# Sampling: the pick axis as broadcast column planes compared on VectorE, and line matmuls ahead of the spread in each step

### What does this kernel compute?

```python
off = conv2d(x, W_ref, pad=1) + b_ref                       # x: 32 x 16 x 64 x 64
off = off.transpose(0, 2, 3, 1).reshape(B, Hh, Ww, Cc, 4, 2)
offs = concatenate([off, zeros, 2.0 - off], axis=-2)        # 9 places
coords = offs + base                                        # base: pixel / (size - 1), in 0..1
...
ix = ((xn + 1.0) * Ww - 1.0) * 0.5
x0 = floor(ix); wx = ix - x0                                # the same for iy, y0, wy
samp = g(y0, x0) * (1 - wy) * (1 - wx) + g(y0, x0 + 1) * (1 - wy) * wx \
     + g(y0 + 1, x0) * wy * (1 - wx) + g(y0 + 1, x0 + 1) * wy * wx   # g is 0 outside
out = einsum('bhwck,ck->bhwc', samp, W_ws) + b_ws
return out.transpose(0, 3, 1, 2) + x
```

### Which lines change?

Only one axis, the line axis, still goes through the spread. Two tiles (a double: 512 pixels of the first half of a field's rows and 512 of the second) are spread by two matmuls with all 128 output lanes, and ACT evicts them as two tiles of 512 columns. For the other axis the offset stage now computes, beside the distance, the column pair in which the pixel falls: it rounds the place to an even column and to an odd one (`picks`) and keeps the share between both (`shares`). Picks go to HBM and come back for each pair and field with every value broadcast to 32 partitions; DVE compares them with the partition's column number and multiplies by the line product (`is_equal`, `mult`). The image's columns are reordered into even and odd ones by POOL. After the fold DVE multiplies by the shares, one 128x128x512 matmul adds the two parities of each pixel (the join, in the centre step of the next pair), and DVE multiplies by a mask made of the signs, which tells offset from mirrored values. PE's order in a step is line matmuls, spread of three steps ahead, fold. smp_t has three single banks, smp_line two pairs of banks. The offset stage stores three planes of one axis, picks, signs, shares and edges.

```diff
@@ offset_planes, VectorE
-                dve.tensor_tensor(rest[n % RING][:], dist[n % RING][:], out[slot(n)][:, 0:SIDES:PARTS, cols(n)],
-                                  ALU.subtract).then_inc(rest_done, 1)
+                dve.tensor_tensor(rest[s][:], across_dist[s][:], out[slot(n)][:, 0, cols(n)], ALU.subtract).then_inc(rest_done, 1)
+
+            def even(n):
+                dve.wait_ge(rounded_done, n + 1)
+                dve.tensor_scalar(out[slot(n)][:, PICKS_AT, cols(n)], rounded[n % 2][:], -WHOLE, None, ALU.add
+                                  ).then_inc(even_done, 1)
...
+                dve.scalar_tensor_tensor(apart[s][:], out[slot(n)][:, PICKS_AT, cols(n)], -2.0, at[s][:], ALU.mult, ALU.add
+                                         ).then_inc(apart_done, 1)
...
+            def odd(n):
+                dve.wait_ge(apart_done, n + 1)
+                dve.scalar_tensor_tensor(out[slot(n)][:, PICKS_AT + 1, cols(n)], apart[n % 2][:], 0.0,
+                                         out[slot(n)][:, PICKS_AT, cols(n)], ALU.is_ge, ALU.add).then_inc(odd_done, 1)
@@ Ready: what is loaded for each pair
-        return [(self.coords[m][row:row + DATA, :], planes[first:first + PARTS, b, c * FIELD + m, :])
-                for row, first in ((0, PARTS), (XROW, 0))]
+        return [(self.coords[m][h * XROW:h * XROW + DATA, :], at.planes[:, h, b, c * FIELD + m]) for h in range(SPANS)]
+    def picks_of(self, q, m, at):
+        b, c = images(q)
+        return [(self.picks[m][:, i, :], at.picks[b.start + i, c * FIELD + m].rearrange("h t x -> (h t) x").unsqueeze(1)
+                 .broadcast_to([SPANS * PARITIES, SIDE // PARITIES, SPAN_PIX])) for i in range(PAIR)]
@@ sample_and_weigh, TensorE: the spread
-                for half in range(2):
-                    pe.matmul(t[half * SIDE:(half + 1) * SIDE, 0, :], spread[0:XROW, 0, half * SIDE:(half + 1) * SIDE],
-                              pixels[0:XROW, at * n:(at + 1) * n], start=True, stop=True)
-                for half in range(2):
-                    k = at - i + half
-                    last = pe.matmul(t[half * SIDE:(half + 1) * SIDE, 1, :], spread[XROW:FULL, 0, i * SIDE:(i + 1) * SIDE],
-                                     pixels[XROW:FULL, k * n:(k + 1) * n], start=True, stop=True)
+                    for half, t in enumerate((a, b)):
+                        rows = slice(half * XROW, (half + 1) * XROW)
+                        last = pe.matmul(t[:], spread[rows, 0, :], pixels[rows, :, j * n:(j + 1) * n], start=True, stop=True)
@@ sample_and_weigh, TensorE: the line matmuls of a double
-                            n, rhs = COLS, across(step - 1 + half, slice(0, COLS), i)
-                        last = pe.matmul(line[half * SIDE:(half + 1) * SIDE, 0:n], image[slot][i * SIDE:(i + 1) * SIDE, :], rhs,
-                                         start=True, stop=True)
+                            last = pe.matmul(lines[i][half * SIDE:(half + 1) * SIDE, :], columns[slot][d, :], by[d, half, :],
+                                             start=True, stop=True)
+            def join_step(q, line):
+                pe.wait_ge(product_done, q + 1)
+                return pe.matmul(line[:], gather[:], product[:], start=True, stop=True)
@@ sample_and_weigh, TensorE: the order of a step
                 for p in range(STEPS):
+                    line_step(q, slot, p, before, unit)
                     if p + AHEAD < STEPS:
                         spread_step(q, slot, p + AHEAD)
                     elif after:
                         spread_step(q + 1, 1 - slot, p + AHEAD - STEPS)
-                    if p in LINE_STEPS:
-                        line_step(q, slot, p, unit)
-                    if p == 1 and before:
-                        fold_step(q - 1, GROUPS - 1)
...
+                    if tile not in (EDGE, CENTRE) and tile % 2 and tile > 1:
+                        fold_step(q, tile // 2 - 1)
@@ sample_and_weigh: sizes
-        AHEAD = 6
-        AWAY_RING, X_RING, LINE_RING = 10, 6, 3
+        AHEAD = 3
+        T_BANKS, AWAY_RING, NEAR_RING, LINES = 3, 4, 4, 2
-        t_ps = [ps(f"t{s}", [FULL, 2, COLS]) for s in range(2)]
-        line_ps = [ps(f"line{s}", [FULL, COLS]) for s in range(LINE_RING)]
+        t_ps = [ps(f"t{s}", [FULL, COLS]) for s in range(T_BANKS)]
+        line_ps = [[ps(f"line{s}{i}", [FULL, COLS]) for i in range(PAIR)] for s in range(LINES)]
@@ sample_and_weigh, ScalarE
-                act.activation(away[step % AWAY_RING][:, :, 0:n], t_ps[s][:, :, 0:n], ACT.Abs, scale=ONE).then_inc(away_done, 1)
+                for half, t in enumerate((a, b)):
+                    act.activation(to[:, half, :], t[:], ACT.Abs, scale=ONE).then_inc(away_done, 1)
@@ sample_and_weigh, VectorE: the pick, and what follows the fold
-                dve.scalar_tensor_tensor(to, by, ONE, line, ALU.subtract, ALU.mult).then_inc(picked_done, 1)
+                    dve.scalar_tensor_tensor(
+                        picked[(PAIR * tile + i) % (2 * GROUP)][:].rearrange("p (r x) -> p r x", r=PHASES),
+                        picks[m][:, i, :].rearrange("p (r x) -> p r x", r=PHASES)[:, :, j * n:(j + 1) * n], column[:, 0:1],
+                        lines[i][:].rearrange("p (r x) -> p r x", r=PHASES), ALU.is_equal, ALU.mult).then_inc(picked_done, 1)
...
+                dve.tensor_tensor(product[:], value_ps[:], share[slot][:], ALU.mult).then_inc(product_done, 1)
...
+                dve.tensor_tensor(value[slot][:].rearrange("p (g r w) -> p r g w", **per),
+                                  line[:].rearrange("p (r g w) -> p r g w", **per),
+                                  mask[:].rearrange("p (r g w) -> p r g w", **per), ALU.mult).then_inc(done, 1)
@@ sample_and_weigh, GpSimd
+                pool.tensor_copy(columns[slot][:].rearrange("p (t k) -> p t k", t=PARITIES),
+                                 image[slot][:].rearrange("p (k t) -> p t k", t=PARITIES)).then_inc(columns_done, 1)
...
+                pool.tensor_scalar(mask[:], sign[slot][:], kind[:, 0:1], 0.5, ALU.mult, ALU.add).then_inc(mask_done, 1)
```

More of the change, by code:

```diff
@@ L1226, in _ @@
                     pe.wait_ge(x_loaded[s], (g // IN_SLOTS + 1) * 32)
[L1228 removed]
+                since(pe, across_done, n - RING + 1)
                 for axis in range(2):
@@ L1333, in _, with edge, part2 @@
                                         ).then_inc(strips_loaded, 16)
[L1334 to L1337, removed]
-                pool.wait_ge(rest_done, n + 1)
-                pool.tensor_tensor(out[slot(n)][:, 1:SIDES:PARTS, cols(n)], rest[n % RING][:],
-                                   zero[:].unsqueeze(2).broadcast_to([FULL, 2, COLS]), ALU.add).then_inc(part2_done, 1)
+            for t, value in ready.cleared:
+                pool.memset(t, value).then_inc(cleared, 1)
+            def edge(g):
+                n = g * UNITS
+                s, o, line = n % 2, edge_out[g % SLOTS], slice(0, SIDE)
+                dist = pick_dist[s][:, line]
+                pool.wait_ge(first_dist_done, g + 1)
+                pool.tensor_scalar(o[:, 0, :], dist, 0.0, None, ALU.add).then_inc(edge_link, 1)
+                pool.wait_ge(edge_link, g * 3 + 1)
+                pool.tensor_tensor(edge_rest[:], dist, o[:, 0, :], ALU.subtract).then_inc(edge_link, 1)
+                pool.wait_ge(edge_link, g * 3 + 2)
+                pool.tensor_scalar(o[:, 1, :], edge_rest[:], 0.0, None, ALU.add).then_inc(edge_link, 1)
+                pool.wait_ge(edge_link, g * 3 + 3)
+                pool.tensor_tensor(o[:, 2, :], edge_rest[:], o[:, 1, :], ALU.subtract).then_inc(edge_done, 1)
+            def part2(n):
+                pool.wait_ge(rest_done, n + 1)
+                pool.tensor_scalar(out[slot(n)][:, 1, cols(n)], rest[n % 2][:], 0.0, None, ALU.add).then_inc(part2_done, 1)
+            for n in range(TOTAL + 1):
+                if n:
+                    part2(n - 1)
+                if n < TOTAL and n % UNITS == 0:
+                    edge(n // UNITS)
 PAIR = 2
@@ L1458, in sample_and_weigh @@
         FULL = nc.NUM_PARTITIONS
-        coords, edge_coords, spread, fold, fold_edge, centre_w, image = (
-            ready.coords, ready.edge_coords, ready.spread, ready.fold, ready.fold_edge, ready.centre_w, ready.image)
-        side, sums, w_all, b_col, ident = ready.side, ready.sums, ready.w_all, ready.b_col, ready.ident
+        coords, picks, edge_coords, spread, fold, fold_edge, centre_w, image = (
+            ready.coords, ready.picks, ready.edge_coords, ready.spread, ready.fold, ready.fold_edge, ready.centre_w, ready.image)
+        gather, column, share, sign, kind = ready.gather, ready.column, ready.share, ready.sign, ready.kind
+        sums, w_all, b_col, ident = ready.sums, ready.w_all, ready.b_col, ready.ident
         mixed_image = ready.mixed_image
@@ L1677, in line_step @@
-            def line_step(q, slot, p, unit):
-                tile, first, step = SEQ[p], bank(q, p), q * STEPS + p
```

(123 more changed lines are left out.)

491 lines of the change are left out of this document (282 added, 209 removed).

### Where does the old version spend its time?

How to read it: one execution, slowest core, us unless ns; L and a number is a source line. 1 busy time by engine, 2 the same in 40 slices (tenths; PEclk the granted TensorE clock), 3 DMA queues, 4 the chain that set the end, 5 groups by cost and what they waited for, 6 DMA issues and landing times. The chain is left out here.

```text
span 3451.8 us, 48327 instructions; the slowest of 8 cores (3397.7 to 3451.8 us)
## 1 busy us (share of the span) xinstructions
PE 2664.4 (77%) x18320; PEld 1271.0 (37%) x18320; DVE 1432.1 (41%) x2408; ACT 1344.2 (39%) x1768; POOL 884.4 (26%) x1256
## 2 busy tenths in 40 slices
PE   3899999969899944444443628888888888888869
PEld 2688888858544411121111102222222222222212
DVE  8356655646010010000003235555555566666642
ACT  7222122221122200000000217777777777777740
POOL 3111111110000000000001224555555555555532
PEclk9999999979988977676776869999999999999989
DMA  3111011154586877878877980000000011111111
GB/s 98 32 47 34 32 34 34 56 166 139 136 267 236 271 164 156 142 140 140 129 131 80 176 166 17 21 22 22 21 22 22 26 30 29 34 29 29 30 43 51
DMA packets 257502, 298.13 MB, mean 86 GB/s; under 512 B 118020, under 2 KB 180504, under 8 KB 252632
## 3 DMA queue, kind: packets, MB, share of 16 engines
q1 hardware_dynamic: 194296, 185.75, 21.7%
q10 hardware_dynamic: 55808, 87.04, 12.9%
q0 software_dynamic: 7168, 22.26, 2.0%
HBM read 237.28 MB, written 53.50 MB: 84 GB/s over the span
## 5 line engine op out<-in xcount | busy, mean ns | idle before, releaser
L1759 ACT ACTIVATE smp_away<-smp_t 128x1024 int32<-128x1024 f32 (+1 forms) x1056 | 984.6, 1017 | 280.3 <-PE smp_t L1669 255.2
L1770 DVE SCALAR_TENSOR_TENSOR smp_picked<-smp_away,smp_line 128x512 f32<-128x512 int32 x1024 | 657.7, 684 | 518.3 <-PE smp_line L1703 518.3
L1858 POOL TENSOR_SCALAR smp_near<-smp_away 128x512 f32<-128x512 int32 (+1 forms) x1056 | 637.4, 612 | 608.9 <-PE smp_line L1703 502.3
L1703 PE MATMUL smp_line<-smp_near,ready_image 64*64 64x512 f32 (+1 forms) x4352 | 547.5, 575 | 24.2 <-DVE smp_picked L1770 24.2
L1665 PE MATMUL smp_t<-ready_coords,ready_spread 64*64 64x512 bf16 x2048 | 367.6, 395 | 148.2 <-ACT smp_away L1759 104.5
L1669 PE MATMUL smp_t<-ready_coords,ready_spread 64*64 64x512 bf16 x2048 | 367.6, 395 | 0.0
L294 PE MATMUL att_proj<-feats_coarse,att_w_coarse 128*128 128x512 f32 x768 | 306.3, 399 | 16.9 <-POOL att_w_fine L480 16.9
L1665 PEld LDWEIGHTS smp_t<-ready_coords,ready_spread 64*64 64x64 bf16 x2048 | 92.7, 104 | 604.1 <-ACT smp_away L1759 538.6
L296 PE MATMUL att_proj<-feats_fine,att_w_coarse 128*128 128x512 f32 x768 | 300.4, 391 | 0.0
L295 PE MATMUL att_proj<-feats_coarse,att_w_fine 128*128 128x512 f32 x768 | 299.9, 391 | 0.0
L1253 ACT ACTIVATE off_sign<-off_raw,off_bias 128x64 bf16<-128x64 f32 x8 | 2.5, 314 | 749.0 <-PE off_raw L1232 641.3
(11 more groups left out here) (202 smaller groups left out, 2794.8 us busy)
## 6 DMA issues: line engine op xcount, KB each, us to landing
win_slots<-in_Wv_w_dram SPq DMA_DIRECT2D x64, 1024.0 KB
exp_w<-in_Wout_w_dram ACTq DMA_DIRECT2D x16, 2048.0 KB
window_w<-in_Wout_w_dram ACTq DMA_DIRECT2D x14, 2048.0 KB
planes<-off_out ACTq DMA_DIRECT2D x8, 1536.0 KB, 15.7
ready_coords<-planes SPq DMA_DIRECT2D x256, 48.0 KB
attended<-exp_y SPq DMA_DIRECT2D x128, 66.0 KB, 17.7
off_x_in<-attended SPq DMA_DIRECT2D x8, 1056.0 KB
ln_x<-in_tokens_dram SPq DMA_DIRECT2D x16, 512.0 KB
```

The lines of the kernel that those rows point to most:

```text
L1703: last = pe.matmul(line[half * SIDE:(half + 1) * SIDE, 0:n], image[slot][i * SIDE:(i + 1) * SIDE, :], rhs, start=True, stop=True)
L1759: act.activation(away[step % AWAY_RING][:, :, 0:n], t_ps[s][:, :, 0:n], ACT.Abs, scale=ONE).then_inc(away_done, 1)
L1770: dve.scalar_tensor_tensor(to, by, ONE, line, ALU.subtract, ALU.mult).then_inc(picked_done, 1)
L1858: pool.tensor_scalar(near[w % X_RING][:, 0:n], away[step % AWAY_RING][:, 0, 0:n], -1.0 / ONE, 1.0, ALU.mult, ALU.add).then_inc(weight_done, 1)
```

### How fast was the old version?

| | |
|---|---|
| time, median of 3 runs | 3484.11 us (3445.29 to 3567.19) |
| time of the profiled execution | 3453.59 us |
| its span, slowest core | 3451.8 us (cores 3397.7 to 3451.8) |
| PE / PEld busy | 2664.4 us (77%) / 1271.0 us (37%) |
| DVE / ACT / POOL busy | 1432.1 (41%) / 1344.2 (39%) / 884.4 us (26%) |
| first and last line matmul of the sampling stage | at 2080.0 and 3332.8 us |
| ACT smp_t to smp_away, 128x1024 | 1056 times, 984.6 us busy, 280.3 us idle before, released by PE smp_t |
| DVE smp_line to smp_picked, 128x512 | 1024 times, 657.7 us busy, 518.3 us idle before, released by PE smp_line |
| POOL smp_away to smp_near, 128x512 | 1056 times, 637.4 us busy, 612 ns each |
| DMA moved over the span | 298.13 MB, mean 86 GB/s |

### What was predicted before the run?

The prediction took TensorE as the sampling stage's limit, about 3.6 us per two doubles instead of 4.65: -265 us, +45 us for join and edge fold, +20 us for first picks, net -200 us, about 3245 us, between 3175 and 3360.

### Did it help?

The kernel now needs 14.8% more time.

The changed kernel took 3979.43 us (median of 10 runs, 3958.38 to 4122.06) against 3515.21 us for the kernel before (10 runs beside it): a ratio of 1.148, with a 95% interval of 1.143 to 1.153. The forecast was 3245 us.

The account below looks back on a forecast made before the run.

Parts of the forecast that it names:

- up to 271 GB/s, and these packets are of 4 KB, so I give that little weight: Sampling stage, broadcast picks of 4.2 MB per pair: other slices moved up to 271 GB/s, so slow feeding was thought unlikely.
- The number of the rival, 3900 us: Sampling stage: picks cannot be fed, 78 GB/s, 54 us a pair instead of 39, about 3900 us; chance of slower 0.04.
- The starting point: Whole kernel: the time before, not stated in the prediction, from which net -200 us gives about 3245 us.
- The limit of the engines: Sampling stage: TensorE becomes the limit at about 3.6 us for two doubles instead of 4.65, -265 us over 256 periods.
- the join and edge folds: Sampling stage, new work per pair: join and edge fold beside the centre step, some 1.5 us, +45 us in all.
- The start of the stage: Start of the sampling stage: the first pair must wait for 4 MB of picks, +20 us.
- The clock: Sampling stage: a granted clock of 0.85 with TensorE fully busy would take back half of the gain, 3350 us.
- The price of a pick: VectorE, sampling stage: four picks, 4 x 0.68 = 2.7 us, with a compare instead of a subtract.
- The order, line matmuls first: TensorE, sampling stage: with lines first and spreads three steps ahead nothing should stall it; no separate size given.

### Why was the prediction wrong?

The forecast was 3245 us, between 3175 and 3360, with a chance of 0.90 for faster. The kernel took 3979 us, 15% more than before (3515 us).

The main cause: each load of picks names its source as 4 rows x 32 copies x 2048 pixels, and a load with 4 as the outermost dimension of its source kept only four of the sixteen DMA engines busy (exactly four packets were in flight 74% of the time). The sampling stage moved a flat 97 GB/s at a DMA share of 0.26, and a pair's 5.2 MB took 53.5 us, where its computing takes 32.2. With the same bytes named so that the outermost dimension is 32 (below: the loads mended), the kernel took 3438.16 us; with 2, 5262.15 us; without the loads of the picks after the first pair, 3332.8 us. The Trainium skill, DMA: Bandwidth & Descriptors, rules for kernel authors, says that an outermost dimension below 16, a leading broadcast among them, confines the whole DMA to at most that many engines. By that rule 2, 4 and 32 allow two, four and sixteen engines, and the traces agree: shares of 0.14, 0.26 and 0.70.

Point by point:

- **The step that failed: "up to 271 GB/s, and these packets are of 4 KB, so I give that little weight".** The danger was named, that the broadcast picks cannot be fed, and then dismissed by a rate that other transfers of this kernel reach. In these runs the rate followed the access pattern, at equal bytes and equal rows of 4 KB, and the pattern stood in the diff: `rearrange("h t x -> (h t) x").unsqueeze(1)`, broadcast to 4 x 32 x 2048. The forecast put nothing in its sum for feeding the picks after the first pair; it cost (53.5 - 32.2) x 32 = 682 us. Of these, (53.5 - 35.8) x 32 = 566 us went with the outermost dimension of 32; the other 115 us are the price of the traffic on all engines.
- **The number of the rival, 3900 us, came close by luck.** The prediction had named one way to end slower: the picks can't be fed, 54 us a pair, about 3900 us (its own terms, (54 - 39) x 32 on top of the median of 3484, give 3964). It took 78 GB/s from a stretch whose DMA engines were three quarters busy, and 4.2 MB a pair. Here the engines were a quarter busy, the rate was 97 GB/s and a pair moved 5.2 MB; the two errors cancel. A stretch with busy engines says nothing on a load that cannot use them.
- **The starting point, too low.** 3245 is 200 under 3445.29, the lowest of the three runs before; under their median, 3484.11 us, it would have been 3284.
- **The limit of the engines, right.** Forecast were 3.6 us for two doubles with TensorE as the limit; the changed kernel shows 3.68 where no load is late, and with the loads of the picks left out TensorE is 98.68% busy. Forecast for the pairs' compute were -265 us and +45 us for the join and edge folds, -220 us together. With those loads left out a pair took 32.2 us against 39.1 before, (32.2 - 39.1) x 32 = -221 us. That the sum is met to 1 us is in part luck: 256 periods of 3.68 us instead of 4.65 are -248 us, so the join and the edge fold cost some +27 instead of +45.
- **The start of the stage, mis-sized.** Forecast were +20 us for the first pair's picks. From the first convolution matmul to the first pick the median of the eight cores went from 189 to 258 us, +69 us. One part was not seen in the diff: the stage's output slots went from three to two. Giving the third back, with the loads mended, shortened the stretch from 254 to 234 us, in one run; the rest stays open.
- **The clock, wrong way round.** Feared was a lower granted clock, as in slices of 0.7 to 0.8 on the page before "where TensorE is fully busy". That was misread: the slices at 0.7 are those with TensorE 40 to 69% busy, and only two at 0.8 have it 90% busy or more. With the loads mended and TensorE 98.68% busy the granted clock of the window was 1.00; in the changed kernel, with TensorE 51.60% busy, it was 0.74.
- **The price of a pick, too low and without weight.** VectorE's compare took 743 ns where the subtract took 684. With the loads left out VectorE is 75% busy, so it isn't on the path.
- **The order, line matmuls first, made next to no difference:** with the loads mended, 3438.16 us with lines first and 3453.56 us with the spread first, ratios to the kernel before of 0.989 (0.979 to 1.000) and 0.994 (0.991 to 0.998). A pair took 35.8 to 36.0 us with lines first and 36.2 to 36.4 with the spread first.

The account closes to within some 20 us: -221 us of computing, +682 us of waiting for loads, +69 us in the offset stage are +530 us; the ratio of 1.148 on runs of some 3450 to 3500 us is +510 to +520.

Even with the loads mended, most of the 221 us doesn't reach the end. A pair takes 35.8 us, not 32.2. The first 16 pairs take 32.2 us each, but from the 18th on, where GpSimd waits 6.6 us a pair for samples that come back from HBM, a pair takes 40.1 us against 32.4 without the picks' traffic. This takes back (35.8 - 32.2) x 32 = 115 us. The offset stage takes back another 65 us, from a median of 189 to 254. Some 40 us are left, and the mended kernel's 3438.16 us are still outside the forecast range.

### What carries over to other kernels?

Before a broadcast load is priced by its bytes, read the outermost dimension of its source: with a count of 4 in front of the copies these loads used a quarter of the DMA engines. The mended loads take one of the four rows each, of both images, with the copies in front (`unsqueeze(0)`, 32 of them), and moved 159 GB/s instead of 97. In a profile the sign is a flat rate at a DMA share near a small number of sixteenths (0.25 or 0.26 here, 0.14 with 2) while engines wait in a ring for each other; then follow one wait in the timeline back to the DMA behind it. And a plan that trades engine time for traffic can pay twice, once in the rate and once in the small loads that are issued among large ones: here an image of 32 KB took 10.5 us, and even with the loads mended GpSimd waited 99.0 us for returned samples, where without the picks' traffic it waited 6.6.

### What did the runs show of the hardware that was not expected?

In the sampling stage the granted clock was lower where TensorE waited long: in windows of 100 us it was 0.70 with TensorE 46.87% busy (outermost dimension 2), 0.94 with 81.97% and 1.00 with 98.68% (outermost dimension 32). The busy share alone doesn't decide it: the kernel before, whose waits are short, had 1.00 from 2600 to 2700 us with TensorE 87.63% busy, and the profiled execution of the changed kernel had 0.81 from 300 to 400 us, ahead of this stage, with TensorE 100% busy. In the timeline the eight instructions of a line step took 1.09 us in the dense stretch and 1.99 us right after TensorE had waited 4.13 us; the ratio, 1.8, is near that of the two levels, 2.4 and 1.2 GHz. So a late load costs its wait and then, for a while, slower matmuls.

With more DMA engines at work each packet took longer. A packet of 4 KB took 159 ns where two or four were in flight and 304 ns where mostly 15 or more were. So the rate went from 97 to 159 GB/s and not to four times 97, also because TensorE had become the limit (98.68% busy); what the packets then wait for was not tested.

GpSimd needed 1045 ns for 1024 columns of smp_near where it had needed 618 ns for 512, so one instruction over two tiles took some 190 ns less than two over one.
